# A second staging buffer for the expert weights, laid over the mixer's weights

### Which function is being tuned?

```python
for each of 8 sequences of 512 tokens (D = 256):
    h = layernorm(x) * (1 + ca) + sa
    x = x + ga * mixer(h)            # in_proj, grouped causal conv, gate, layernorm, fc, cproj, out_proj
    h = layernorm(x) * (1 + cb) + sb
    logits = h @ Wr.T + br           # 8 experts, the best 2 for each token
    w = softmax(top2(logits))
    y = sum over the 2 chosen e of w[e] * (relu(h @ W1[e].T + b1[e]) @ W2[e].T + b2[e])   # FF = 1024
    x = x + gb * layernorm(h + y) (gamma, beta)
```

### What was edited?

The float16 weights of the mixer's first three products (`in_w`, `conv_w`, `fc_w`) become parts of one tensor, `mixer_w`, which has exactly the size of one expert's float32 weights. Experts with odd numbers are staged in it, those with even numbers in the old place. Each buffer has a semaphore of its own. The load of expert 1 waits until the mixer's last fc product is done, and the load of expert 2 is ordered right behind it, both now after `s_hi(NB - 1)`. From there on every load is ordered one expert earlier: the load of expert e + 4 behind the split of expert e + 2.

```diff
-        stage_w = pool_f[:, 0:WE]
-        in_w = sb("in_w", [P, 2, KD * 2 * INNER], F16)
-        conv_w = sb("conv_w", [P, 2, KI * TAPS * G], F16)
-        fc_w = sb("fc_w", [P, 2, KI * D], F16)
+        mixer_w = sb("mixer_w", [P, 2 * WE], F16)
+        ...
+        in_w, conv_w, fc_w = weight(KD * 2 * INNER), weight(KI * TAPS * G), weight(KI * D)
+        assert w_at == 2 * WE
+        stage_of = [pool_f[:, 0:WE], mixer_w[:, :].bitcast(F32)]
...
+        W_LOADED = [sem("w_loaded_even"), sem("w_loaded_odd")]
...
         def load_w(eng, e):
-            eng.dma_start(stage_w[:, 0:KD * FF]...).then_inc(S["w_loaded"], 16)
-            eng.dma_start(stage_w[:, KD * FF:WE]...).then_inc(S["w_loaded"], 16)
+            stage = stage_of[e % 2]
+            eng.dma_start(stage[:, 0:KD * FF]...).then_inc(W_LOADED[e % 2], 16)
+            eng.dma_start(stage[:, KD * FF:WE]...).then_inc(W_LOADED[e % 2], 16)
...
             def w_split(e, quarters=range(WQ)):          # ScalarE; VectorE's reads stage_of[e % 2] too
-                act.wait_ge(S["w_loaded"], (e + 1) * 32)
+                act.wait_ge(W_LOADED[e % 2], (e // 2 + 1) * 32)
...
             def w_next(e):
-                act.wait_ge(S["w_ready"], e * WQ)
+                if e == 1:
+                    act.wait_ge(S["u_ps"], NB * KD)
+                else:
+                    act.wait_ge(S["w_ready"], (e - 1) * WQ)
                 load_w(act, e)
...
             run(act, body)
-            w_next(1)
             xn2_norm(NB - 2, 0)
             ...
             s_hi(NB - 1)
+            w_next(1)
+            w_next(2)
             h2T_hi(NB - 2)
             ...
             w_split(1)
-            w_next(2)
+            w_next(3)
...
                             w_split(e + 2)
-                            if e + 3 < NE:
-                                w_next(e + 3)
+                            if e + 4 < NE:
+                                w_next(e + 4)
```

More of the change, by code:

```diff
@@ L100, in adaln_kernel, with weight @@
                     for n in range(2)] + [front_f[:, :].bitcast(F16).rearrange("p (h n) -> p h n", h=2)]
-        in_w = sb("in_w", [P, 2, KD * 2 * INNER], F16)
-        conv_w = sb("conv_w", [P, 2, KI * TAPS * G], F16)
-        fc_w = sb("fc_w", [P, 2, KI * D], F16)
+        mixer_w = sb("mixer_w", [P, 2 * WE], F16)
+        w_at = 0
+        def weight(n):
+            nonlocal w_at
+            w_at += 2 * n
+            return mixer_w[:, w_at - 2 * n:w_at].rearrange("p (h n) -> p h n", h=2)
+        in_w, conv_w, fc_w = weight(KD * 2 * INNER), weight(KI * TAPS * G), weight(KI * D)
+        assert w_at == 2 * WE
+        stage_of = [pool_f[:, 0:WE], mixer_w[:, :].bitcast(F32)]
         out_w = sb("out_w", [P, 2, KI * D], F16)
@@ L236, in adaln_kernel @@
         payload scattered base_ready table_step tables_ready filled meta_step xm_loaded
-        meta_loaded xmT_ps xmT_hi xmT_lo w_loaded w_conv w_ready b2_loaded l1_ps hf_done hm_hi hm_lo y_ps
+        meta_loaded xmT_ps xmT_hi xmT_lo w_conv w_ready b2_loaded l1_ps hf_done hm_hi hm_lo y_ps
         meta_used wcur_done b2_scaled b2w_done yw_done acc_added rows_added wait_passed
@@ L301, in load_w @@
             w1, w2 = W1T[e:e + 1], W2T[e:e + 1]
[L302 to L305, removed]
+            stage = stage_of[e % 2]
+            eng.dma_start(stage[:, 0:KD * FF].rearrange("p (k n) -> p k n", k=KD),
+                          w1.rearrange("a (k p) n -> p (a k) n", p=P)).then_inc(W_LOADED[e % 2], 16)
+            eng.dma_start(stage[:, KD * FF:WE].rearrange("p (k n) -> p k n", k=KF),
+                          w2.rearrange("a (k p) n -> p (a k) n", p=P)).then_inc(W_LOADED[e % 2], 16)
         def wait_alone(eng, semaphore, value):
@@ L691, in w_split @@
             def w_split(e, quarters=range(WQ)):
-                act.wait_ge(S["w_loaded"], (e + 1) * 32)
+                act.wait_ge(W_LOADED[e % 2], (e // 2 + 1) * 32)
                 for q in quarters:
                     c = slice(q * (WE // WQ), (q + 1) * (WE // WQ))
-                    act.activation(split_of[e % 3][:, 0, c], stage_w[:, c], ACT.Copy, scale=WS)\
+                    act.activation(split_of[e % 3][:, 0, c], stage_of[e % 2][:, c], ACT.Copy, scale=WS)\
                         .then_inc(S["w_conv"], 1)
             def w_next(e):
-                act.wait_ge(S["w_ready"], e * WQ)
+                if e == 1:
+                    act.wait_ge(S["u_ps"], NB * KD)
+                else:
+                    act.wait_ge(S["w_ready"], (e - 1) * WQ)
                 load_w(act, e)
@@ L1111, in w_split @@
                     dve.wait_ge(S["w_conv"], e * WQ + q + 1)
-                    dve.scalar_tensor_tensor(out=split_of[e % 3][:, 1, c], in0=stage_w[:, c], scalar=WS,
+                    dve.scalar_tensor_tensor(out=split_of[e % 3][:, 1, c], in0=stage_of[e % 2][:, c], scalar=WS,
                                              in1=split_of[e % 3][:, 0, c], op0=ALU.mult, op1=ALU.subtract)\
```

### What does the profiler show before the change?

One profiled execution on the slowest core, in us unless ns is written; L12 is line 12 of the kernel. 1 busy time (PEld: TensorE's weight loads), 2 busy tenths in 40 slices (PEclk: granted clock), 3 DMA queues, 4 the chain that ended last, 5 costly groups with the idle time before them and its releaser, 6 DMA issues.

```text
span 852.3 us, 18386 instructions
## 1 busy us (share of the span) xinstructions
PE 722.3 (85%) x6372; PEld 550.6 (65%) x6372; DVE 529.0 (62%) x1275; ACT 351.5 (41%) x694; POOL 389.8 (46%) x478
## 2 busy tenths in 40 slices
PE   5478999999999998613999799999999999999700
PEld 3154665656565664512988699988889998898600
DVE  5555568676676777671757555557755555755464
ACT  4233463554646353131435433335533333533343
POOL 1400235354645556352356355556555555555511
PEclk9698999999999998755999999999999999999955
DMA  8440617544354336245437433335533333323388
GB/s 273 134 62 0 107 53 216 106 114 117 75 142 99 96 63 194 63 164 175 123 56 167 138 50 50 50 48 138 143 57 50 50 50 49 47 48 50 85 257 146
DMA packets 76906, 87.41 MB, mean 103 GB/s; under 512 B 16168, under 2 KB 67640, under 8 KB 76736
## 3 DMA queue, kind: packets, MB, share of 16 engines
q1 hardware_dynamic: 48576, 45.44, 19.7%
q0 software_dynamic: 19104, 26.75, 18.7%
q10 hardware_dynamic: 9184, 14.68, 5.2%
HBM read 53.45 MB, written 37.59 MB: 107 GB/s over the span
## 4 chain that ended last, share of the span: by engine, by line
PE 59%; DVE 13%; issue 8%; DMA 6%; ACT 5%; POOL 5%; SPq 2%; DVEq 1%; POOLq 0%; ACTq 0%
PE bank L281 18%; PE bank L282 17%; PE bank L283 17%; DVE r_sb L933 2%; PE bank L1633 2%; PE bank L1403 1%; DMA front_pool<-in_x 1%; DMA weight_pool<-in_W2T 1%; DVE sq L860 1%; DMA moe_sum<-y_w,idcur 1%; POOL x L475 1%; DVE weight_pool L1112 1%; ACT xn L666 1%; DVE fin_st L1310 1%; DVE rT L938 1%
## 5 line engine op out<-in xcount | busy, mean ns | idle before, releaser
L795 ACT ACTIVATE r_sb<-bank,b1c 128x256 f32<-128x256 f32 x288 | 119.4, 473 | 237.0 <-PE bank L283 233.7
L582 POOL DMA_INDIRECT moe_sum<-y_w,idcur x72 | 118.7, 1648 | 169.5 <-DVE y_w L1300 148.3
L281 PE MATMUL bank<-xmT,weight_pool 128*128 128x256 f16 x400 | 110.5, 276 | 1.6 <-DVE xmT L1272 1.6
L282 PE MATMUL bank<-xmT,weight_pool 128*128 128x256 f16 x400 | 110.4, 276 | 0.0
L283 PE MATMUL bank<-xmT,weight_pool 128*128 128x256 f16 x400 | 110.4, 276 | 0.0
L281 PE MATMUL bank<-weight_pool,rT 128*128 128x256 f16 x400 | 109.1, 273 | 0.1
L283 PE MATMUL bank<-weight_pool,rT 128*128 128x256 f16 x400 | 109.0, 273 | 0.0
L282 PE MATMUL bank<-weight_pool,rT 128*128 128x256 f16 x400 | 109.0, 273 | 0.0
L1289 DVE TENSOR_TENSOR rT<-r_sb,rT 128x512 f16<-128x512 f32 x144 | 100.5, 698 | 5.0
L1287 DVE CAST rT<-r_sb 128x512 f16<-128x512 f32 x144 | 63.2, 439 | 61.4 <-ACT r_sb L795 58.7
L1300 DVE SCALAR_TENSOR_TENSOR y_w<-bank,wcur,b2w 128x256 f32<-128x256 f32 x72 | 31.5, 478 | 93.1 <-PE bank L283 85.2
(11 more groups left out here) (264 smaller groups left out, 1775.5 us busy)
## 6 DMA issues: line engine op xcount, KB each, us to landing
xm<-expert_lists SPq DMA_DIRECT2D x37, 256.0 KB
front_pool<-in_x SPq DMA_DIRECT2D x16, 512.0 KB, 3.7
weight_pool<-in_W1T ACTq DMA_DIRECT2D x7, 1024.0 KB, 5.6
weight_pool<-in_W2T ACTq DMA_DIRECT2D x7, 1024.0 KB, 9.3
out_x<-modulation_rows SPq DMA_DIRECT2D x8, 512.0 KB, 10.3
out_x<-x POOLq DMA_DIRECT2D x8, 512.0 KB, 6.1
moe_sum<-h2x SPq DMA_DIRECT2D x7, 512.0 KB, 4.4
expert_lists<-filler SPq DMA_DIRECT2D x8, 264.0 KB, 2.1
```

Source lines behind the costliest of these rows:

```text
L281: pe.matmul(ps, sh, mh, start=first, stop=False)
L282: pe.matmul(ps, sh, ml, start=False, stop=False)
L582: pool.indirect_dma_start(out=moe_acc, out_offset=bass.IndirectOffsetOnAxis(ap=idcur[:, j:j + 1], axis=0), in_=y_w[:, j, :], in_offset=Non ...
L795: act.activation(hf[:, c, :], bank[c // 2][:, (c % 2) * T:(c % 2 + 1) * T], ACT.Relu, bias=b1c[:, e * KF + c:e * KF + c + 1], scale=1 / WS)\
```

### How long did it take before?

| what | value |
| --- | --- |
| median of 3 runs | 854.0 us (853.99 to 857.06) |
| the profiled execution's own time | 854.07 us |
| its span | 852.3 us |
| TensorE (PE) busy | 722.3 us, 85% |
| VectorE (DVE) busy | 529.0 us, 62% |
| GpSimd (POOL) busy | 389.8 us, 46% |
| ScalarE (ACT) busy | 351.5 us, 41% |
| mean granted TensorE clock | 0.916 of full speed |
| read from and written to DRAM | 53.45 MB and 37.59 MB |

### What happened to the run time?

Run time stayed within half a per cent, down by 0.37%.

The changed kernel takes 850.8 us, median of 16 runs (847.9 to 856.5), against 854.3 us before (16 runs): the ratio is 0.9963, 95% interval 0.9945 to 0.998, or 3.2 us faster (1.7 to 4.7). Run once more beside two of the experiments it took 850.35 us, ratio 0.9952 (0.9932 to 0.9972), 4.1 us faster. The executions of the changed kernel spread more widely than those of the kernel before: all 28 on record lie between 846.7 and 856.5 us (standard deviation 2.6 us), the 68 of the kernel before between 850.6 and 859.5 us (1.6 us), and the medians of these two sets are 4.1 us apart.

The account below looks back on a forecast made before the run. TensorE was taken as the bound most of the time, with the load of expert 4 ending last where the change acts. Saving 3.4 us idle plus 1.7 us clock, 5.1 us, from 854.3 gave 849 us, range 846 to 853.

Parts of the forecast that it names:

- 3.4 us of idle time: Before TensorE's second layer at the split of expert 4: 3.4 of 4.12 us idle saved by loading expert 4 earlier.
- 1.7 us of clock: TensorE after that idle time: granted clock 0.91 against 1.00 before, 0.09 of 18.57 us, 1.7 us to regain.
- What was to stay: TensorE's idle time at the split of expert 4: 0.7 us remains, ready at about 475.5, first ReLU pair until 476.2.
- nothing else in the loop over the experts gains: Other experts' splits: none waits for a load, so no saving beyond the one at expert 4.
- the slip: Copies of h2T at 345.03, behind loads 1 and 2: some 1.5 us later, absorbed by VectorE's 3.06 us of idle time.
- the rival that was named: Between mixer and experts: 4 MB delay small transfers and scatters, or issues overrun; costs 7 us, 856 us; slower by over 0.5%: 0.08.
- the last one: Whole kernel: the 5.1 us saved around expert 4's split taken as the kernel's saving, giving 849 us; over 0.5% faster: 0.59.

### Why was the prediction right in its mechanism and put the gain too high?

**The main cause is the wait for one load.** Of eight expert weights only those of expert 4 came late, since expert 1 has a single tile: with one buffer their load was ordered 6.8 us after the split of expert 3 began, and ScalarE, ready for the split of expert 4 at 464.84 us, stood 5.35 us until 470.19. With the second buffer the load is ordered 37.8 us before the split of expert 3, and the split of expert 4 does not wait. Both directions were run. With the kernel before and only 64 KB loaded for expert 4 (the other weights of that expert left out), the time fell by 5.7 us (4.1 to 7.4), from 854.8 to 849.2 us. With the changed kernel and this load held back to where the one buffer had put it, the gain vanished (ratio to before 0.9994, 0.9979 to 1.0009). That run also moved the load of expert 5 by one tile, so part of its cost may be a tile that waited for its rows beside that load. With the weights merged into one tensor and nothing else changed, the time stayed (1.0001).

**Its size where it acts was nearly right.** Foretold for the tiles around that split was 3.4 us of idle time and 1.7 us of clock, 5.1 us. In the traces TensorE's idle time before the second layer went from 4.12 to 1.03 us, 3.1 us, and the clock behind it from 0.91 over 18.57 us to 1.00, 1.7 us; the four tiles around it took 52.06 us before and 47.23 us after, 4.8 us less. What was to stay, because ScalarE still waits for VectorE's low half before it orders the next load, was put at 0.7 us and is 1.03 us. The clock's share is less certain than it looks: in the kernel with the merged tensor, with 3.66 us of idle time, the tile after it lost 2.8 us to the clock, against 1.5 us in the same tile of the kernel before.

**That nothing else in the loop over the experts gains was right.** The tiles behind those around the split take 307.3 us before and 307.4 us after; the four ahead of them take 43.4 us before and 42.7 and 43.7 us in two profiles after.

**That the two loads (4 MB) ordered together between mixer and experts are absorbed was right, the slip only at times.** ScalarE's copy of h2T behind them was to slip by 1.5 us into idle time of VectorE. In the changed kernel's two traces it did not slip, as it waited 2.3 us for TensorE, which waited for GpSimd. In the trace of a variant with the same code up to there the issues ran long, the copy stood 3.06 us behind them and came 2.2 us later, and the tanh after it only 0.4 us later: there it was absorbed as foretold. Two transfers beside the 4 MB did slow down (12.7 and 9.3 us to land, 4.5 and 3.5 us before), the rival that was named, but from the last tanh before the scatters to the first expert tile it is 23.4 us before and 23.9 and 23.1 us in two profiles after. From the seventh of the mixer's eight sequences to that tile it is 95.7 us before and 95.7 and 94.9 us after. Ordering load 2 later gave 7.9 us over before in one set of runs and 3.4 us in a second beside the changed kernel's 4.1 us: no cost that holds.

**The step that missed is the last one: that what the stretch saves is what the kernel saves.** The sum took all of the program ahead of the change as equal, and made 5.1 us, over 0.5%, the likeliest. Measured were 3.2 us (1.7 to 4.7), which leaves 5.1 us out, and, again, 4.1 us (2.4 to 5.8), which does not; both are under 0.5% (0.37% and 0.48%). In the changed kernel's trace the first expert tile begins 4.5 us later than before, and this is there already at the seventh of the mixer's eight sequences (306.06 against 301.56 us), ahead of the first load that the change moves. Nine traces of the kernels tried have that point anywhere from 301.6 to 306.4 us. The steps that lead there differ by about 1.7 us for the same matmuls: the one before it took 37.5, 39.1 or 40.8 us at a granted clock of 1.00, 0.96 or 0.92.

**What stays open.** The three traces with one buffer have that point at 301.6 to 302.7 us, the six with two at 302.6 to 306.4 us, and the 28 executions of the changed kernel spread more widely (standard deviation 2.6 us) than the 68 of the kernel before (1.6 us). Whether the programs with two buffers meet the low clock more often, for a reason of their own, or this is chance, was not tried. It could account for the 0.7 to 1.6 us by which the change gained less than the stretch. With the weights merged and the loads left as they were, the time did not change, so the layout alone is not the reason.

### What carries over to other kernels?

Where the number of tiles between two loads varies with the data, a single staging buffer may be late only for the shortest stretch, as here for one load of eight: look for that one wait in the trace, and price it by the idle time on the bound engine plus the clock lost after it, not by the wait itself (here 5.35 us of ScalarE's wait, 4.12 us of TensorE's idle time, 4.8 us saved in all). A load that is ordered early enough for its reader can still hold up the small transfers that are in flight beside it, so place it where none of them is awaited soon. And a saving of half a per cent is of the size of the clock's spread over executions: compare marks within a trace before the totals, and do not take a few executions that agree for certainty: five of one variant lay within 0.5 us of each other at 847.8 us, and twelve more of the same kernel lay between 846.8 and 858.7 us.

### What did the runs show of the hardware that was not expected?

- ScalarE issues a DMA while ACTIVATEs ahead of it in program order have not begun. With both buffers and the load of expert 4 placed behind the split of expert 3, the load came behind four ACTIVATEs in program order, and it was issued at 453.36 us, before the first of these began at 453.80. It does wait for a semaphore: where, in a second variant, the wait for VectorE's half was put in front of it, the load went out 6.83 us after the split began, as in the kernel before. There another load, behind a split that itself stood for its weights until 473.33, was issued at 473.45, with three of the four ACTIVATEs still to come.
- In the first of these two variants the rows of one tile (256 KB) took 7.5 us beside 2 MB of weights that another engine had ordered, against a median of 3.0 us in the changed kernel, and cost TensorE 3.58 us of idle time.
- One mixer step of 339 matmuls took 37.5, 39.1 or 40.8 us in different executions, at a granted clock of 1.00, 0.96 and 0.92; the executions of one kernel spread over 9.8 us (the changed kernel, 846.7 to 856.5) and over 12 us (with load 2 ordered later, 846.8 to 858.7).
